# Layers 2 and 4 of a fused graph network: the softmax reciprocals turned once per row and spread through DRAM

## The diff under test

In layers 2 and 4 VectorE writes only the 24 reciprocals of a row, into the first 24 columns of a zeroed 128x128 tile. TensorE turns that tile in one transpose at the end of step 1, into the free half of the second `att` bank; ScalarE copies 24 rows of it; SyncE writes them to DRAM (12 KB) and reads them back in four broadcast transfers, one for each head of a group, 96 KB each. The heads stay in `att` until VectorE multiplies them, now in step 6, by the spread reciprocals. The high part moves from step 6 to 7; the low part and the projection keep their steps. The copy of the heads falls away in these layers. The residual sum of GpSimd, which reads `x` before the next `x` is loaded, moves from step 2 to 3, and in SyncE's program the new transfers stand between the load of the bias and the load of `x`.

```diff
@@ -54,11 +54,11 @@
 
 
 NAT = 9
-WEIGH, TURN, SCALE, HI, LO, OUT = 1, 4, 5, 6, 7, 8
+WEIGH, TURN, SCALE, HI, LO, OUT = 1, 1, 6, 7, 7, 8
 SUM = {False: 0, True: OUT + 1}
 ESTIMATED, APPLY = {False: 4, True: 1}, {False: 6, True: 2}
 
-KEEP_RES = 2
+KEEP_RES = 3
 KEEP_EDGE = {True: 2, False: 8}
 FOLDS = 4
 FOLDED = N // 4
@@ -168,21 +168,22 @@
         self.w_hi, self.w_lo = weights
         self.xTs, self.norms = turned, [norm]
 
-    def rows_of_heads(self, sb):
+    def rows_of_heads(self, sb, *names):
 
         rows = [P, GP, QT * H, 1] if self.proj else [P, NH, QT]
-        for name in ("negmax", "total", "rz"):
+        for name in names:
             yield sb(f"L{self.n}_{name}", rows)
 
     def alloc_first(self, sb):
 
-        self.negmax, self.total, self.rz = self.rows_of_heads(sb)
+        self.negmax, self.total, self.rz = self.rows_of_heads(sb, "negmax", "total", "rz")
         self.neg_beta = sb("L0_neg_beta", [P, 1])
         self.kq_bias = sb("L0_kq_bias", [P, 2, KC])
 
     def alloc_late(self, sb):
 
-        self.negmax, self.total, self.rz = self.rows_of_heads(sb)
+        self.negmax, self.total = self.rows_of_heads(sb, "negmax", "total")
+        self.rz = self.total
         self.probs = sb("L_probs", [P, NPB, QT, N])
         self.v = sb("L_v", [P, T, D])
         self.v_bias, self.o_bias = sb("L_v_bias", [P, D])[:], sb("L_o_bias", [P, D])[:]
@@ -191,6 +192,7 @@
         self.rz_wide = sb("L_rz_wide", [P, QT, D])
         self.onT = sb("L_onT", [P, 2, GROUPS, N], F32R)
         self.absmax = sb("L_absmax", [P, GP, QT * H, 1])
+        self.rz_rows, self.rz_turned = sb("L_rz_rows", [P, P]), sb("L_rz_turned", [P, P])
         self.fold = sb("L_fold", [P, QT, N // 2])
         self.folded = sb("L_folded", [P, FOLDS, QT, FOLDED])
 
@@ -209,6 +211,7 @@
         if self.proj:
             self.negmax, self.total, self.rz, self.absmax = o.negmax, o.total, o.rz, o.absmax
             self.v_bias, self.o_bias, self.rz_wide, self.onT = o.v_bias, o.o_bias, o.rz_wide, o.onT
+            self.rz_rows, self.rz_turned = o.rz_rows, o.rz_turned
             self.fold, self.folded = o.fold, o.folded
         else:
             self.o = o.rz_wide
@@ -535,6 +538,7 @@
         att_full = sem("att_full")
         oT_ready = sem("oT_ready")
         rz_step = sem("rz_step")
+        rz_full, rz_taken, rz_out, rz_wide = sem("rz_full"), sem("rz_taken"), sem("rz_out"), sem("rz_wide")
         scaled = sem("scaled")
         scaled_hi = sem("scaled_hi")
         scaled_split = sem("scaled_split")
@@ -556,6 +560,7 @@
 
         xs = [x_in] + [nc.dram_tensor(f"x_after{n}", (B * N, D), F32, kind="Internal").ap()
                        for n in range(3)] + [out]
+        rz_dram = nc.dram_tensor("rz_by_head", (QT * H, P), F32, kind="Internal").ap()
         adj_v = adj_in.rearrange("(n b) (q p) k -> b n p q k", b=GP, p=P)
 
         def nodes(ap):
@@ -606,11 +611,13 @@
                 proj_full.per, proj_hi.per = PROJ_USES, V_USE
                 proj_free.per = PROJ_USES if L.proj else V_USE
                 proj_act.per = 0 if L.proj else QT
-                oT_ready.per = len(BANKS)
+                oT_ready.per = 0 if L.proj else len(BANKS)
                 att_free.per = (2 if L.proj else 1) * QT
-                att_full.per = att_free.per
+                att_full.per = QT
                 heads_full.per = len(BANKS)
                 rz_step.per = 3 if L.proj else 0
+                rz_full.per = rz_taken.per = 1 if L.proj else 0
+                rz_out.per, rz_wide.per = (16, 16 * J) if L.proj else (0, 0)
                 scaled.per = scaled_hi.per = scaled_split.per = 1 if L.proj else 0
                 sc_full.per = sc_read.per = exp_done.per = ptp_full.per = H
                 abs_done.per = H // 2 if L.proj else 0
@@ -744,6 +751,20 @@
                     elif L.leads and fixed and B <= GP * i + b + 1 < B + GP:
                         wait_apart(sp, sc_read, sc_read.at(graph(i, b - 1), H))
                         load_next_adj((b + 1) % GP)
+                    if prev and L.proj:
+
+                        wait_apart(sp, rz_taken, rz_taken.at(graph(i, b - 1), 1))
+                        sp.dma_start(rz_dram, L.rz_turned[0:QT * H, :]).then_inc(rz_out.h, 16)
+                        if is_graph(i, b - 2):
+                            wait_apart(sp, scaled, scaled.at(graph(i, b - 2), 1))
+                        elif L.joined:
+                            wait_apart(sp, ln_step, ln_step.past(L, i, b - 2, None, layers[L.n - 1].steps - 2))
+                        wait_apart(sp, rz_out, rz_out.at(graph(i, b - 1), 16))
+                        for j in range(J):
+                            rows = rz_dram.rearrange("(a g j q) n -> j a g (q n)", a=1, q=QT, j=J)[j]
+                            sp.dma_start(L.rz_wide[HD * j:HD * j + HD, :, :].rearrange(
+                                             "p q d -> p (q d)").rearrange("p (g n) -> p g n", g=GROUPS),
+                                         rows.broadcast_to([HD, GROUPS, N])).then_inc(rz_wide.h, 16)
                     if later and (cur or L.joined):
 
                         wait_apart(sp, kept, kept.past(L, i, b, 1, 1))
@@ -859,7 +880,8 @@
             g_.memset(ahead[:], 1.0).then_inc(pool_step.h, 1)
             g_.memset(behind[:], 1.0).then_inc(pool_step.h, 1)
             g_.memset(root[:], -0.5).then_inc(pool_step.h, 1)
-            pool.wait_ge(pool_step.h, 4)
+            g_.memset(layers[1].rz_rows[:], 0.0).then_inc(pool_step.h, 1)
+            pool.wait_ge(pool_step.h, 5)
             g_.affine_select(out=ident[:], in_=ident[:], compare_op=ALU.not_equal, fill=1.0, base=0,
                              pattern=[[-1, P]], channel_multiplier=1).then_inc(init_done.h, 1)
 
@@ -963,7 +985,7 @@
                     pool.wait_ge(b_loaded.h, b_loaded.base + 16 * L.n_bias)
                     if L.n == 0:
                         g_.tensor_scalar(L.neg_beta[:], L.neg_beta[:], -1.0, None, ALU.mult).then_inc(pool_step.h, 1)
-                        pool.wait_ge(pool_step.h, 5)
+                        pool.wait_ge(pool_step.h, 6)
 
                 def unit(i, u, this, nxt, before, last, early, done):
                     def biases(ns):
@@ -1167,16 +1189,6 @@
                                     mm = t_.transpose(att_ps[q][:, P * gr:P * gr + P], L.oT[:, gr, P * q:P * q + P],
                                                       ident[:])
                                 mm.then_inc(att_full.h, 1)
-                        if prev and L.proj and s == TURN:
-
-                            pe.wait_ge(rz_step.h, rz_step.at(graph(i, b - 1), 3))
-                            for part, groups in enumerate(BANKS):
-                                pe.wait_ge(oT_ready.h, oT_ready.at(graph(i, b - 1), part + 1))
-                                for m, gr in enumerate(groups):
-                                    for q in range(QT):
-                                        mm = t_.transpose(att_ps[part][:, N * m + P * q:N * m + P * q + P],
-                                                          L.rz_wide[:, q, P * gr:P * gr + P], ident[:])
-                                mm.then_inc(att_full.h, 1)
                         if prev and L.proj and OUT <= s < OUT + QT:
 
                             q = s - OUT
@@ -1189,6 +1201,10 @@
                             turn(i, n, h)
                         if prev and s == GATHER:
                             heads(i, b - 1)
+                        if prev and L.proj and s == TURN:
+
+                            pe.wait_ge(rz_step.h, rz_step.at(graph(i, b - 1), 3))
+                            t_.transpose(att_ps[1][:, N:N + P], L.rz_rows[:], ident[:]).then_inc(rz_full.h, 1)
                         yield
 
                 def unit(i, u, this, nxt, before, last, early, done):
@@ -1354,12 +1370,15 @@
                         if prev and L.proj and s == HI:
                             act.wait_ge(scaled.h, scaled.at(graph(i, b - 1), 1))
                             a_.activation(L.onT[:, 0, :, :].rearrange("p c n -> p (c n)"),
-                                          L.rz_wide[:].rearrange("p q d -> p (q d)"), ACT.Copy
+                                          L.oT[:].rearrange("p g n -> p (g n)"), ACT.Copy
                                           ).then_inc(scaled_hi.h, 1)
-                        if prev and s == GATHER + 1:
+                        if prev and L.proj and s == TURN + 1:
+                            act.wait_ge(rz_full.h, rz_full.at(graph(i, b - 1), 1))
+                            act.wait_ge(rz_out.h, rz_out.at(graph(i, b - 1), 0))
+                            a_.activation(L.rz_turned[0:QT * H, :], att_ps[1][0:QT * H, N:N + P], ACT.Copy
+                                          ).then_inc(rz_taken.h, 1)
+                        if prev and not L.proj and s == GATHER + 1:
                             n = b - 1
-                            if L.proj and is_graph(i, n - 1):
```

(32 more changed lines are left out.)

## The computation

```python
q = (x @ Wq.T).reshape(B, N, NUM_HEADS, HEAD)
k = (x @ Wk.T).reshape(B, N, NUM_HEADS, HEAD)
v = (x @ Wv.T + bv).reshape(B, N, NUM_HEADS, HEAD)
a = jnp.einsum('bnhd,bmhd->bhnm', q, k) * SCALE + encoding_bias[:, None, :, :]
pad_mask = jnp.all(a == 0, axis=-1)
a = jnp.where(pad_mask[..., None], -jnp.inf, a)
a = jax.nn.softmax(a, axis=-1)
a = jnp.nan_to_num(a)
o = jnp.einsum('bhnm,bmhd->bnhd', a, v).reshape(B, N, HIDDEN)
return o @ Wo.T + bo
```

## Baseline

| what | value |
|---|---|
| time, median of 3 (lowest to highest) | 3528.86 us (3528.21 to 3534.01) |
| the profiled execution's own time | 3532.84 us |
| its span | 3531.1 us |
| busy share: PE, PEld, DVE, ACT, POOL | 97%, 89%, 85%, 68%, 57% |
| chain that ended last, by engine | PE 69%, issue 7%, DVE 6%, SPq 5%, POOL 5%, ACT 4%, DMA 3% |
| DVE L1630, spreading the reciprocals, 64 times | median 1238 ns |
| ACT L1365, copy of the heads, 128x512 and 128x256 in turn | one pair 0.85 us in the trace |
| DVE L1650 and L1652, the multiplication, 64 times each | median 680 and 414 ns |
| ACT L1334 in wait for L_kq_stack transfers (L777) | 115.2 us, 60 times |

### Its profile

The page is one execution under the profiler, slowest core; times in us unless marked ns, Lnnn a source line. Parts: engine busy times, 40 slices in busy tenths (PEclk is TensorE's granted clock), DMA queues, the critical chain, the costliest instruction groups (busy, mean ns, idle before and its releaser), DMA issues.

```text
span 3531.1 us, 99545 instructions
## 1 busy us (share of the span) xinstructions
PE 3435.8 (97%) x26752; PEld 3152.7 (89%) x26752; DVE 3012.6 (85%) x10104; ACT 2402.4 (68%) x7576; POOL 2004.7 (57%) x2796
## 2 busy tenths in 40 slices
PE   8999999989999999989999999999998999999998
PEld 7999999979999999978989989989987999999997
DVE  6888888888888888887888888888887888888886
ACT  6899999988888888872323323323335888888886
POOL 2333333347777777764545545545545777777775
PEclk9999999999999999999999999999999999999998
DMA  5555555556555565541110110110114556565553
GB/s 162 151 153 153 154 154 154 152 156 139 129 131 138 123 142 125 136 127 47 52 36 28 31 36 28 31 36 28 31 41 97 135 126 143 122 140 131 132 134 84
DMA packets 204046, 374.92 MB, mean 106 GB/s; under 512 B 31664, under 2 KB 138416, under 8 KB 203952
## 3 DMA queue, kind: packets, MB, share of 16 engines
q1 hardware_dynamic: 203952, 373.81, 42.6%
HBM read 96.87 MB, written 50.33 MB: 42 GB/s over the span
## 4 chain that ended last, share of the span: by engine, by line
PE 69%; issue 7%; DVE 6%; SPq 5%; POOL 5%; ACT 4%; DMA 3%; DVEq 1%; POOLq 0%; ACTq 0%
PE proj L1020 32%; PE probsT L1119 8%; PE att L1241 7%; PE scores L1100 5%; PE att L1020 5%; SPq L777 5%; PE att L1146 4%; PE scores L1020 4%; ACT L_probs L1350 2%; DMA L_kq_stack<-L_kq_parts 2%; POOL L_fold L945 2%; DVE L_shifted L1565 2%; POOL L_folded L950 1%; PE proj L1030 1%; PE probsT L1213 1%
## 5 line engine op out<-in xcount | busy, mean ns | idle before, releaser
L1350 ACT ACTIVATE L_probs<-L_shifted,L_negmax 128x256 f32<-128x256 f32 x2304 | 1155.4, 510 | 43.8 <-DVE L_negmax L1565 35.5
L1565 DVE CUSTOM_DVE_ANT_0 L_shifted<-scores,adj_tiles 128x256 f32<-128x256 f32 x2304 | 876.9, 417 | 287.6 <-PE scores L1100 219.3
L945 POOL TENSOR_TENSOR L_fold<-L_shifted 128x256 f32<-128x256 f32 x768 | 584.3, 761 | 329.9 <-DVE L_negmax L1565 291.8
L1119 PE MATMUL probsT<-ident,L_probs 128*128 128x128 f32 x4608 | 686.2, 273 | 5.3 <-ACT L_pT L1374 3.6
L975 POOL TENSOR_TENSOR L_hp<-L_hp,L_pT 128x384 f32<-128x384 f32 x384 | 418.2, 1096 | 445.8 <-ACT L_hp L1419 429.9
L1374 ACT ACTIVATE L_pT<-probsT 128x512 f32<-128x512 f32 x960 | 565.0, 595 | 60.9 <-PE probsT L1119 60.9
L1119 PEld LDWEIGHTS probsT<-ident,L_probs 128*128 128x128 f32 x4608 | 532.1, 140 | 10.0 <-ACT L_probs L1350 4.8
L1419 ACT ACTIVATE L_hp<-proj 128x384 f32<-128x384 f32 x384 | 189.0, 492 | 507.8 <-PE proj L1020 507.8
L1100 PE MATMUL scores<-L_kq_stack 96*128 96x256 f32 x2304 | 510.4, 303 | 16.4 <-DVE L_negmax L1565 10.1
L1020 PE MATMUL proj<-L_w_hi,L_xT_odd 128*128 128x384 f32 x1728 | 486.9, 347 | 13.1 <-DVE L_kq_parts L1513 12.7
L1020 PE MATMUL proj<-L_w_hi,L_xT 128*128 128x384 f32 x1728 | 489.8, 349 | 8.6 <-DVE L_kq_parts L1513 6.8
(11 more groups left out here) (117 smaller groups left out, 7499.2 us busy)
## 6 DMA issues: line engine op xcount, KB each, us to landing
L_kq_stack<-L_kq_parts SPq DMA_DIRECT2D x768, 192.0 KB, 4.0
L_kq_stack<-L_kq_parts SPq DMA_DIRECT2D x768, 96.0 KB, 2.2
x_after<-y SPq DMA_DIRECT2D x96, 384.0 KB, 2.7
x_tiles<-x_after SPq DMA_DIRECT2D x96, 384.0 KB, 3.2
adj_tiles<-adj SPq DMA_DIRECT2D x128, 256.0 KB, 3.7
x_tiles<-x SPq DMA_DIRECT2D x32, 384.0 KB, 3.1
out<-y SPq DMA_DIRECT2D x32, 384.0 KB, 4.5
stage<-L_gnn_Wk SPq DMA_DIRECT2D x3, 576.0 KB, 4.7
```

What stands on the lines that cost most here:

```text
L945: g_.tensor_tensor(L.fold[:], L.shifted[:, h % NSH, :, 0:N // 2], L.shifted[:, h % NSH, :, N // 2:N], ALU.add).then_inc(fold_half.h, 1)
L1119: mm = t_.transpose(pt_ps[h % 2][:, N * kt + P * q:N * kt + P * q + P], L.probs[:, h % NPB, q, P * kt:P * kt + P], ident[:])
L1350: ins = a_.activation(L.probs[:, s % NPB, q, :], L.shifted[:, s % NSH, q, :], ACT.Exp, scale=-1.0, bias=L.row_of(L.negmax, b, s, q), accum ...
L1565: ins = v_.tensor_tensor_reduce(L.shifted[:, h % NSH, q, :], sc_ps[h % 2][:, N * q:N * q + N], L.adj[:, QT * (n % GP) + q, :], 1.0, FMAX, ...
```

## A guess before measuring

The prediction took TensorE to bound the kernel where the change acts: five transposes fewer save about 30 us, less 8 us for trip waits and the later load of x, giving 3507 us, range 3485 to 3550.

## On the chip

Run time went down by 0.51%.

The change makes the kernel faster: 3515.79 us (3508.09 to 3516.61, 5 runs) against 3529.95 us (3528.21 to 3534.01, 5 runs), a ratio of 0.9949 with a 95% interval of 0.9938 to 0.9960.

A forecast was written before the change was run, and what follows sets the result against it.

The forecast's parts named there:

- That TensorE bounds, because it is busy for 793 of 810 us, and that what it no longer does shortens the layers: Layer 4: TensorE's products, busy 793.04 of 810.00 us, set the time; work taken off other engines mostly opens idle time.
- That what VectorE and ScalarE lose is off the path: Per graph, VectorE loses nearly all of 1.24 us spreading, ScalarE 0.85 us copying against 24 rows; neither shortens the path.
- Five transposes at 0.095 us, 30 us in all: TensorE drops five of six transposes, 0.48 us a graph, about 30 us over the 64 graphs of layers 2 and 4.
- The forecast of 22 us in all: Net gain over layers 2 and 4: about 30 us from the transposes, with 8 us taken off.
- That the residual sum in step 3 costs, since x is loaded later: Load of x follows step 3's sum and the new transfers; 3.2 us landing comes close to its use in step 7.
- That the trip is just in time, with waits in part of the graphs: DRAM round trip lands between 2983.5 and 2985, VectorE multiplies near 2984.4; up to a microsecond of waiting in some graphs.
- the 8 us taken off: Deduction from the gain for waits on the DRAM trip and for the later load of x together.
- The fear that the rows land late and the stack transfers start late, 3562 us: Rows 1.5 us late delay stack transfers; TensorE loses 1 us a graph against 0.48 gained; slower by over 0.2%: 0.24.

## Looking back

### Why the time came out near the prediction, and not for the reason given

**The cause.** The time of these layers is set by a loop that goes round once a graph: the stack transfers land, ScalarE makes six copies of the next graph's keys and queries, VectorE makes the low part of the sixth, SyncE issues twelve transfers, which land. It takes 25.7 to 25.8 us a graph before, 25.2 to 25.3 us after. Three delays stood side by side in the first part of that loop, each hiding the others: ScalarE's copies of the heads (0.85 us), TensorE's transposes (0.57 us) and GpSimd's residual sum of 2.11 us in step 2, behind which VectorE waited up to 1.10 us for a fold. The change takes away the first, five sixths of the second, and moves the third to step 3. From the kernel before, leaving out five transposes alone gave a ratio of 0.9996, the copies alone 0.9991, both 0.9976, and both with the residual sum in step 3 gave 0.9899 (3497.19 us), more than the whole change gained (0.9949). Putting five idle transposes back into the changed kernel took it from 3515.79 to 3551.95 us, the copies and VectorE's spread to 3546.68 us. The residual sum was not moved alone, neither in the kernel before nor back in the changed one. That it gains nothing by itself is therefore argued and not shown: in the kernel before, VectorE's wait of 1.10 us ended with TensorE's scores in 14 graphs and with the fold in 12, so that an earlier fold alone should have left it to the scores.

**That TensorE bounds, because it is busy for 793 of 810 us, and that what it no longer does shortens the layers.** This step failed for the kernel before. With five transposes less and nothing else, TensorE was busy for 680.71 in place of 691.93 of 700 us, at the same 25.69 us a graph: the time went into its wait on VectorE, 19.3 in place of 7.1 us. A share of 98.8% said only that TensorE had 0.3 us a graph to spare, not that nothing else had as little. In the changed kernel TensorE's work is on the path: the five idle transposes put back there cost it 0.55 us a graph, 35 us in all, and the time rose by 36.2 us. The Trainium skill ("Perfetto Trace Analysis", Identifying the Most-Contended Engine) says that the most-contended engine is the one of highest occupancy and is to be optimized first, with the reserve that TensorE's headroom is judged by the operations that it gets done or by its weight loads, not by the busy time of its matrix products. Here TensorE has the highest share by either (98.8%, or 92% for the weight loads, against 86% for ScalarE), and the 0.9996 shows that first was not enough.

**That what VectorE and ScalarE lose is off the path.** Wrong for ScalarE. Before, it worked without a gap (0.02 us idle) for 10.25 us from the first to the sixth copy; after, the copies of the heads and the high part are out of that stretch, which takes 8.91 us. Some 0.8 of the 1.34 us are the high part's, and they gain nothing by themselves: made one step later in the kernel before, with nothing else changed, it brought the sixth copy 0.71 us forward, and the kernel was no faster (1.0018), since VectorE was late by as much. Of the 1.34 us, 1.06 us are lost again between the sixth copy and the first issue (2.22 in place of 1.16 us), and 0.17 us come from shorter issues and landings. That makes the 0.45 us a graph. The multiplication now stands in front of the sixth low part, but what VectorE waits for last there is GpSimd's fold, 0.53 us (mean) in each of 28 graphs, and the profile's chain leads from the residual sum of step 3 to that fold. So the third delay was moved and made smaller, not taken away. VectorE also kept more than the prediction gave it, since its narrow product still takes 0.51 of the 1.24 us. Its spread was put back only together with the copies; in that run the distance from the first to the second copy grew by 0.68 us and the other four did not, which is where the copies stand; and the kernel before without copies, without five transposes and with the sum in step 3 (3497.19 us) still has the spread, so the gain doesn't need it gone.

**Five transposes at 0.095 us, 30 us in all.** In the middle of the layers the size was near: 0.44 us a graph in layer 2 and 0.45 us in layer 4, against 0.48 us. It agrees because, once the other two delays are out of the way, the loop shortens until TensorE is nearly the limit again. That this change also took those two out is luck as far as the sum went, which gave them no price. The forecast of 22 us in all was not reached: 24.9 us over the 56 graphs in the middle, less some 9 us that the start of layer 2 and the end of layer 4 gave back in the profiled executions; between the medians 14.2 us were left.

**That the residual sum in step 3 costs, since x is loaded later.** The reverse. The load of x did come close to its use, 3.95 us ahead of it in one graph of the changed kernel (issued at 2966.42, used at 2970.37, where such a load takes 3.1 us in the median to land), but TensorE waited there for VectorE, not for the load; the move to step 3 was worth 27 us where the other two delays were gone.

**That the trip is just in time, with waits in part of the graphs.** It was in time with more to spare. The sum gave it up to 7.8 us, with a write of 2.2 us, four issues of 0.85 us and a landing of 2.2 us; it took 5.3 us in the median, since the first read was issued 1.40 us behind the write and the four issues took 1.75 us (median). It landed 1.5 us (median) ahead of the multiplication, and VectorE waited for it once in 64 graphs, in the last. Without the trip the changed kernel took 3512.69 us, within the interval of 3515.79 us, with the same period in layer 2; in layer 4 its period was 0.40 us longer for a reason not found, so that what the trip costs there is open. What it costs for certain lies at the end: there is nothing left to hide it in the last graph, in the timeline of the changed kernel

```profile
3494.53 0.69 DVE L1669 TENSOR_TENSOR L_oT<-att,L_rz_wide 128x512 f32<-128x512 f32 x1 [7.66 <-DMA L_rz_wide<-rz_by_head]
...
3497.53 0.69 PE L1042 MATMUL att<-L_w_hi,L_onT 128*128 128x384 f32 x1 [8.93 <-DVE L_onT L1532]
```

where the kernel before had

```profile
3518.64 0.69 PE L1020 MATMUL att<-L_w_hi,L_onT 128*128 128x384 f32 x1 [3.11 <-DVE L_onT L1513]
```

TensorE's wait there is 5.8 us longer, which more than covers the 4.1 us that the end is longer. The change from layer 1 to 2 is 2 to 3 us longer too (133.4 to 135.9 us for five graphs in the kernels built on the changed one, 129.7 to 133.0 us in those built on the one before), also without the trip; why was not found. So the 8 us taken off were near what the ends cost, 6 to 9 us, but not for waits in part of the graphs.

**The fear that the rows land late and the stack transfers start late, 3562 us.** It named the loop that does set the time, but the trip didn't touch it: the twelve issues and the landing took 14.01 us after and 14.18 us before.

### What to carry to other kernels

Before crediting an engine that is busy for 99% of a stage, follow what its neighbours wait for once around a whole period; an engine without a gap between two fixed points (here ScalarE, at 86% of the time) bounds as much. When delays lie side by side in such a loop, leaving out one shows next to nothing, and each looks worthless until all of them go; and each looks decisive when it is put back into the kernel where they are gone. So test both ways, from the kernel before and from the changed one.

### What the runs showed that was not expected

- Behind the write of 12 KB to DRAM the first read, which waits for it, was issued 1.40 us (median; 1.38 to 3.21) after the write's own issue, and the four reads had landed 3.87 us (median) after the first was issued: 5.3 us for the trip from issue to landing, beside the 12 stack transfers and the other loads and stores of each graph.
- The transfers brought the share of the DMA engines from 0.57 to 0.63 in layer 4, and the stack transfers did not get slower: 14.01 against 14.18 us for twelve issues and the last landing.
- The narrow product of 24 reciprocals a row took VectorE 0.51 us in the median (0.185 to 0.523), so a thirty-second of the columns still cost two fifths of the 1.24 us.
